# Embedding and first normalizations as one pipelined block, and two normalizations in a row as one pass, in a two-layer transformer on one Trainium2 core

**Trace summary.** How to read it: one execution, slowest core, us unless ns; L and a number is a source line. 1 busy time by engine, 2 the same in 40 slices (tenths; PEclk the granted TensorE clock), 3 DMA queues, 4 the chain that set the end, 5 groups by cost and what they waited for, 6 DMA issues and landing times. The chain is left out here.

```text
span 2984.0 us, 44686 instructions
## 1 busy us (share of the span) xinstructions
PE 2553.8 (86%) x16776; PEld 1466.0 (49%) x16776; DVE 1854.2 (62%) x3645; ACT 1308.9 (44%) x2520; POOL 448.2 (15%) x1172
## 2 busy tenths in 40 slices
PE   5678898898988578875876999999999999999567
PEld 4345566666665334434444555555555555555343
DVE  3645555555553578865775666666666666666444
ACT  0213444444444146662332555555555555555434
POOL 0233333333333212221000000000000000000000
PEclk9999999999999579996995999999999999999779
DMA  0370331132300232200000000000000000000000
GB/s 30 124 155 6 51 51 24 28 51 51 51 1 1 47 45 33 33 1 26 1 1 9 1 1 1 1 1 1 1 1 1 1 1 1 1 1 1 1 18 13
DMA packets 25405, 64.64 MB, mean 22 GB/s; under 512 B 12905, under 2 KB 13868, under 8 KB 20044
## 3 DMA queue, kind: packets, MB, share of 16 engines
q1 hardware_dynamic: 25196, 61.79, 10.6%
HBM read 30.13 MB, written 9.44 MB: 13 GB/s over the span
## 5 line engine op out<-in xcount | busy, mean ns | idle before, releaser
L1132 DVE TENSOR_REDUCE wide_part<-psum 128x1 f32<-128x512 f32 x1024 | 656.9, 683 | 104.6 <-PE psum L1115 99.0
L432 ACT ACTIVATE wide_probs<-psum 128x512 f32<-128x512 f32 x1024 | 528.6, 604 | 399.1 <-PE psum L1127 373.5
L399 PE MATMUL psum<-wide_probs,X 128*64 128x512 f32 x2048 | 495.7, 605 | 0.0
L959 DVE TENSOR_REDUCE relative_part<-psum 128x1 f32<-128x512 f32 x360 | 233.0, 686 | 119.0 <-PE psum L931 61.0
L1115 PE MATMUL psum<-XH,wide_QH 64*128 64x512 f32 x1024 | 240.8, 463 | 28.8 <-DVE wide_part L1132 28.1
L399 PEld LDWEIGHTS psum<-wide_probs,X 128*64 128x64 f32 x2048 | 124.2, 136 | 230.0 <-issue 148.8
L530 POOL TENSOR_TENSOR H<-H,wide_scaled 128x256 f32<-128x256 f32 x64 | 47.0, 734 | 1181.5 <-DVE wide_scaled L471 1181.5
L1123 PE MATMUL psum<-wide_QH,XH 64*128 64x512 f32 x512 | 201.4, 393 | 0.0
L1122 PE MATMUL psum<-wide_QH,XH 64*128 64x512 f32 x512 | 201.4, 393 | 0.0
L1126 PE MATMUL psum<-wide_QH,XL 64*128 64x512 f32 x512 | 200.7, 392 | 0.0
L1127 PE MATMUL psum<-wide_QH,XL 64*128 64x512 f32 x512 | 200.5, 392 | 0.0
(11 more groups left out here) (308 smaller groups left out, 5157.3 us busy)
## 6 DMA issues: line engine op xcount, KB each, us to landing
rel_L<-turned SPq DMA_DIRECT2D x32, 512.0 KB, 12.1
turned<-rconst_staged SPq DMA_DIRECT2D x32, 256.0 KB, 2.4
rel_Q<-rel_R SPq DMA_DIRECT2D x48, 128.0 KB, 5.5
rel_K<-rel_R SPq DMA_DIRECT2D x48, 128.0 KB, 6.3
causal_Q<-turned SPq DMA_DIRECT2D x42, 128.0 KB, 5.3
causal_K<-turned SPq DMA_DIRECT2D x18, 128.0 KB, 6.3
ids<-tokens_dram SPq DMA_DIRECT2D x1, 2048.0 KB
rconst_turn<-rel_turn_dram SPq DMA_DIRECT2D x1, 2048.0 KB, 10.5
```

The costliest lines, as they stand in the source:

```text
L399: last = nc.tensor.matmul(m.bank(O_BANK)[g * W:(g + 1) * W, seen:], ops.values_of(i.g, i.y * GROUP + r), probs[(i.cycle * GROUP + r) % AHE ...
L432: nc.scalar.activation(probs[n % AHEAD][:, seen:], m.bank(S0 + n % SBANKS)[:, seen:], ACT.Exp).then_inc(exp_done, 1)
L959: return nc.vector.tensor_reduce(out, bank, axis=AX.X, op=ALU.max)
L1132: ops.maximum = lambda i, r, bank, out: nc.vector.tensor_reduce(out, bank, axis=AX.X, op=ALU.max)
```

**Timings so far.**

| what | number |
|---|---|
| time, median of 3 runs (lowest, highest) | 2989.07 us (2987.51, 2994.81) |
| the profiled execution: its own time, and the span of its trace | 2985.76 us, 2984.0 us |
| busy share of the span: PE, DVE, ACT, POOL | 86%, 62%, 44%, 15% |
| two loads and the rounding ahead of the embedding | 0.81 to 3.7 us |
| embedding: first load issued, last copy to H ended | 3.98 to 62.1 us |
| first pair of normalizations, on DVE | 62.43 to 88.5 us |
| first load issue of the block behind it; first product of it | 88.97 us; 98.11 us |
| second pair (layer norm, then RMS norm with a weight), on DVE | 967.39 to 987.3 us |
| third pair (layer norm, then layer norm with gamma and beta), on DVE | 2801.77 to 2827.8 us |

**Reference program.**

```python
def _layernorm(x, axis=-1, eps=1e-05):
    m = jnp.mean(x, axis=axis, keepdims=True)
    v = jnp.var(x, axis=axis, keepdims=True)
    return (x - m) / jnp.sqrt(v + eps)

# embedding: token 0 has a zero row; every token gets a position row
tok_emb = token_W[sequence] * (sequence != 0)[..., None]
...             # the position is j - pad_num; a pad behind a separator gets no row
return tok_emb + pos_emb

# in _L0_attn_ref, on inputs that are already normalized
x = (inputs - mu) / jnp.sqrt(var + LN_EPS) * ln_gamma + ln_beta
# in _L0_ffn_ref
h = _rmsnorm(x, ln1_w)      # v * rsqrt(mean(v*v) + 1e-6) * w
# in _L1_ffn_ref
xn = (x - mu) * jax.lax.rsqrt(var + EPS) * gamma + beta

h = _L0_tok_ref(x, ...)
h = h + _L0_attn_ref(_layernorm(h), ...)
h = h + _L0_ffn_ref(_layernorm(h), ...)
h = h + _L1_attn_ref(_layernorm(h), ...)
h = h + _L1_ffn_ref(_layernorm(h), ...)
```

**Modification.** The blocks of the two loads, of the rounding, of the embedding and of the first pair of normalizations become one block. The token numbers come in four parts of 1024 tokens; partition 0 of the number tile, which no token matched before, is filled with -1 (1024 columns at a time, in the first sequence) or with a mask made on the chip (second sequence), and row 0 of the table, doubled for the two sequences, holds the position row: one product a tile remains. Each group of eight tiles then goes through ACT (copy, square, root) and DVE, one behind the other. The two normalizations are computed as one: with v the variance of the source, the second one's divisor is sqrt(v (1 + eps2) + eps1 eps2). `normalize_twice` does the same for the other two pairs on whole tiles, with the result of the first normalization as a third output where it is wanted.

```diff
-def embed(m, tokens, token_W, pe_rows, iota):
+def embed(m, a, X):
...
+            sp.dma_start(raw[:], ids_dram.rearrange("(o n) -> o n", o=1)).then_inc(raw_in, 16)
+            sp.dma_start(col[:], a["iota"]).then_inc(col_in, 16)
+            for g in range(GROUPS):
+                sp.dma_start(ids[1:P, columns(g)], ids_dram[columns(g)].partition_broadcast(P - 1)).then_inc(ids_in[g], 16)
+                if g < 2:
+                    sp.dma_start(ids[0:1, columns(g)], a["minus_one"]).then_inc(ids_in[g], 16)
+            for k in range(2):
+                sp.dma_start(table[k][1:VOCAB, :], a["token_W"][1:VOCAB, :]).then_inc(loaded, 16)
+                sp.dma_start(table[k][0:1, :], a["pe_rows"][:, k * D:(k + 1) * D]).then_inc(loaded, 16)
+            sp.dma_start(m.ident[:], a["ident"]).then_inc(loaded, 16)
+            for k, name in enumerate(("ln_gamma", "ln_beta")):
+                sp.dma_start(affine[:, k * D:(k + 1) * D], a[name].partition_broadcast(P)).then_inc(affine_in, 16)
...
+            pe.wait_ge(loaded, 16 * 5)
+            for t in range(NT):
+                g, j = t // GROUP_T, t % GROUP_T
+                if j == 0:
+                    pe.wait_ge(hot, g + 1)
+                last = nc.tensor.matmul(m.bank(g)[:, j * D:(j + 1) * D], onehot[:, t * P:(t + 1) * P], table[t // TPB][:], start=True,
+                                        stop=True)
+                if j == GROUP_T - 1:
+                    last.then_inc(summed, 1)
...
+            for g in range(GROUPS + 1):
+                if g < GROUPS:
+                    act.wait_ge(summed, g + 1)
+                    nc.scalar.activation(m.H[:, g * BANK:(g + 1) * BANK], m.bank(g), ACT.Copy).then_inc(kept, 1)
+                    act.wait_ge(centred, g + 1)
+                    nc.scalar.activation(square[:, g * BANK:(g + 1) * BANK], X[:, g * BANK:(g + 1) * BANK], ACT.Square).then_inc(squared, 1)
+                    act.wait_ge(spread, g + 1)
+                    nc.scalar.activation(of_tiles(root, g), of_tiles(var, g), ACT.Sqrt, bias=eps_col[:, 0:1],
+                                         scale=(1 + LN_EPS) / D).then_inc(rooted, 1)
...
+            def finish(g):
+                dve.wait_ge(rooted, g + 1)
+                done(nc.vector.reciprocal(of_tiles(root, g), of_tiles(root, g)))
+                done(nc.vector.tensor_tensor(of_group(X, g), of_group(X, g), bcast(of_tiles(root, g), shape, 2), ALU.mult))
+                dve.wait_ge(affine_in, 32)
+                done(nc.vector.tensor_tensor(of_group(X, g), of_group(X, g), bcast(affine[:, 0:D], shape, 1), ALU.mult))
+                done(nc.vector.tensor_tensor(of_group(X, g), of_group(X, g), bcast(affine[:, D:2 * D], shape, 1), ALU.add))
...
+            for g in range(GROUPS):
+                dve.wait_ge(ids_in[g], 32 if g < 2 else 16)
+                if g == 2:
+                    dve.wait_ge(marked, 2)
+                    nc.vector.tensor_tensor(is_sep[:], is_sep[:], is_pad[:], ALU.mult).then_inc(marked, 1)
+                    dve.wait_ge(marked, 3)
+                    nc.vector.tensor_scalar(ids[0:1, S:N], is_sep[:], 1.0, -1.0, ALU.mult, ALU.add).then_inc(marked, 1)
+                    dve.wait_ge(marked, 4)
+                nc.vector.tensor_scalar(onehot[:, columns(g)], ids[:, columns(g)], col[:, 0:1], None, ALU.is_equal).then_inc(hot, 1)
+            dve.wait_ge(loaded, 16 * 5)
+            nc.vector.tensor_copy(m.ident_r[:], m.ident[:])
+            for g in range(GROUPS):
+                dve.wait_ge(kept, g + 1)
+                done(nc.vector.tensor_reduce(of_tiles(sums, g), of_group(m.H, g), axis=AX.X, op=ALU.add))
+                done(nc.vector.tensor_scalar(of_tiles(means, g), of_tiles(sums, g), 1.0 / D, None, ALU.mult))
+                nc.vector.tensor_tensor(of_group(X, g), of_group(m.H, g), bcast(of_tiles(means, g), shape, 2), ALU.subtract).then_inc(centred, 1)
+                if g:
+                    finish(g - 1)
+                dve.wait_ge(squared, g + 1)
+                nc.vector.tensor_reduce(of_tiles(var, g), of_group(square, g), axis=AX.X, op=ALU.add).then_inc(spread, 1)
+            finish(GROUPS - 1)
+
+def normalize_twice(m, src, dst, eps, eps_again, gamma=None, beta=None, once=None):
...
+            nc.scalar.activation(root, var, ACT.Sqrt, bias=eps_col[:, 0:1], scale=(1 + eps_again) / D).then_inc(rooted, 1)
+            if once is not None:
+                nc.scalar.activation(root_once, var, ACT.Sqrt, bias=eps_col[:, 1:2], scale=1.0 / D).then_inc(rooted, 1)
...
+            dve.wait_ge(rooted, 1)
+            done(nc.vector.reciprocal(root, root))
+            if once is not None:
+                dve.wait_ge(rooted, 2)
+                done(nc.vector.reciprocal(root_once, root_once))
+                done(nc.vector.tensor_tensor(tiles(once), tiles(dst), bcast(root_once, shape, 2), ALU.mult))
+            if loads:
+                dve.wait_ge(loaded, 16 * len(loads))
+            for k in range(2):
+                last = nc.vector.tensor_tensor(in_half(dst, k), in_half(dst, k), of_half(root, k), ALU.mult)
+            done(last)
+            for j, _ in loads:
+                done(nc.vector.tensor_tensor(tiles(dst), tiles(dst), bcast(affine[:, j * D:(j + 1) * D], shape, 1),
+                                             ALU.mult if j == 0 else ALU.add))
...
-        load(m, [(m.ident[:], a["ident"]), (m.split[:], a["split"])])
-        rounded(m, [(m.ident_r[:], m.ident[:])])
-        embed(m, a["tokens"], a["token_W"], a["pe_rows"], a["iota"])
-        normalize(m, m.H, X, LN_EPS)
-        normalize(m, X, X, LN_EPS, gamma=a["ln_gamma"], beta=a["ln_beta"])
+        embed(m, a, X)
...
-        normalize(m, m.H, X, LN_EPS)
-        normalize(m, X, Y, RMS_EPS, mean=False, gamma=a["ln1_w"])
+        normalize_twice(m, m.H, Y, LN_EPS, RMS_EPS, gamma=a["ln1_w"], once=X)
...
-        normalize(m, m.H, X, LN_EPS)
-        normalize(m, X, X, LN_EPS, gamma=a["gamma1"], beta=a["beta1"])
+        normalize_twice(m, m.H, X, LN_EPS, LN_EPS, gamma=a["gamma1"], beta=a["beta1"])
```

More of the change, by code:

```diff
@@ L57, in tiles @@
     return t[:].rearrange("p (t c) -> p t c", t=k)
-def embed(m, tokens, token_W, pe_rows, iota):
+def embed(m, a, X):
     nc, tag = m.nc, m.stage("embed")
+    GROUP_T, GROUPS = BANK // D, NT * D // BANK
+    WIDE = GROUP_T * P
     with ExitStack() as c:
[L65 to L74, removed]
-        block = c.enter_context(nc.Block())
-        PER = BANK // D
+        ids = m.sbuf(tag + "_ids", [P, N], I32, c)
+        onehot = m.sbuf(tag + "_onehot", [P, N], F32, c)
+        table = [m.sbuf(f"{tag}_table{k}", [VOCAB, D], F32, c) for k in range(2)]
+        col, raw = m.sbuf(tag + "_iota", [P, 1], F32, c), m.sbuf(tag + "_raw", [1, N], I32, c)
+        is_sep, is_pad = (m.sbuf(tag + n, [1, S], F32, c) for n in ("_is_sep", "_is_pad"))
+        square, affine = m.sbuf(tag + "_square", [P, NT * D], F32, c), m.sbuf(tag + "_affine", [P, 2 * D], F32, c)
+        stat, eps_col = m.sbuf(tag + "_stat", [P, 4 * NT], F32, c), m.sbuf(tag + "_eps", [P, 1], F32, c)
+        sums, means, var, root = (stat[:, k * NT:(k + 1) * NT] for k in range(4))
+        raw_in, col_in, loaded, affine_in, marked, hot, summed, kept, centred, squared, spread, rooted, step = (
+            m.sem(tag + n) for n in ("_raw_in _col_in _loaded _affine_in _marked _hot _summed _kept _centred _squared _spread _rooted "
+                                     "_step").split())
+        ids_in = [m.sem(f"{tag}_ids_in{k}") for k in range(GROUPS)]
+        block = c.enter_context(nc.Block())
+        ids_dram = a["tokens"].rearrange("s b -> (s b)")
+        columns = lambda g: slice(g * WIDE, (g + 1) * WIDE)
+        of_group = lambda t, g: t[:, g * BANK:(g + 1) * BANK].rearrange("p (t c) -> p t c", c=D)
+        of_tiles = lambda t, g: t[:, g * GROUP_T:(g + 1) * GROUP_T]
+        shape = [P, GROUP_T, D]
@@ new lines, in _ @@
+            sp.dma_start(m.ident[:], a["ident"]).then_inc(loaded, 16)
+            for k, name in enumerate(("ln_gamma", "ln_beta")):
+                sp.dma_start(affine[:, k * D:(k + 1) * D], a[name].partition_broadcast(P)).then_inc(affine_in, 16)
+        @block.tensor
+        def _(pe):
+            pe.wait_ge(loaded, 16 * 5)
[7 more added lines that the diff above has]
+                    last.then_inc(summed, 1)
@@ new lines, in _ @@
+        @block.scalar
+        def _(act):
+            for g in range(GROUPS + 1):
[7 more added lines that the diff above has]
+                                         scale=(1 + LN_EPS) / D).then_inc(rooted, 1)
@@ L85, in _ @@
         @block.vector
         def _(dve):
[L87 to L115, removed]
+            n = 0
@@ new lines, in done @@
+            def done(instruction):
+                nonlocal n
+                n += 1
+                instruction.then_inc(step, 1)
+                dve.wait_ge(step, n)
+            def finish(g):
[5 more added lines that the diff above has]
```

(71 more changed lines are left out.)

**After the run.** The kernel needs nearly the same time, 0.37% more.

The changed kernel takes 2999.63 us (median of 7 runs, 2995.36 to 3007.65) where the kernel before takes 2987.54 us: the ratio is 1.0037, with a 95% interval of 1.0025 to 1.0050. It is slower by about 12 us in the medians.

| what | before | after |
|---|---|---|
| the profiled execution; the span of its trace | 2985.76 us; 2984.0 us | 2995.36 us; 2993.6 us |
| busy share of the span: PE, DVE, ACT, POOL | 86%, 62%, 44%, 15% | 84%, 61%, 44%, 15% |
| first product of the embedding | 21.88 us | 87.22 us |
| first load issue of the block behind the front | 88.97 us | 114.80 us |
| second pair, first DVE operation to the next block's first issue | 967.39 to 987.79 us | 992.69 to 1008.85 us |

A forecast was written before the change was run, and what follows sets the result against it. Nothing overlaps where the change acts, as blocks end on barriers, so every microsecond cut comes off the end: 51 us in the front, 11 in the third pair, 4.4 in the second, 66 us in all, giving 2923 us (range 2904 to 2938).

The forecast's parts named there:

- the landing of the loads: Front: about fifteen issues at some 0.45 us each let the tables land at 10.5 us, with a spread of 3 us.
- What the front does behind its loads: Embedding: 32 products take 19.7 us, DVE keeps up, about 7.3 us follow; next block's loads at about 38 us, not 89.
- The later pairs: Second and third pair of normalizations: one pass cuts 4.4 us of 20 and 11 us of 26.
- The clock: Products behind the front: faster pace some 170 us of work later gives back over 66 us, ending at 3000; slower: 0.01.

**Why the prediction was wrong.**

It forecast 2923 us, with a range of 2904 to 2938: 66 us less than the 2989.07 us known then. The kernel came out at 2999.63 us, about 12 us slower than the kernel before (2987.54 us). The main cause is one step of the sum, the landing of the loads: the products of the embedding were to start at 10.5 us and started at 87.2 us. These 76.7 us are about all of the distance from 2923 to 2999.6.

*The loads.* The step said that about fifteen DMA issues of some 0.45 us each would bring the tables, and all that stands ahead of them, onto the chip by 10.5 us. It took the pace of the kernel before (2 MB of token numbers in 7.5 us) for a load that had changed its shape: partition 0 is now filled separately, so the numbers go to 127 partitions instead of 128. The trace after shows such loads at the pace of a single one of the 16 DMA engines (26 GB/s and a DMA share of 0.06, a sixteenth, for 82 us, where the 128 rows had 284 GB/s and 0.76). Two runs show that this is the cause: the changed kernel with each of those loads issued as 112 and 15 rows took 2929.4 us, inside the forecast range, and the kernel before with its load cut into one row and 127 rows took 3060.1 us instead of 2989.0. A smaller part of the step was off too: with the loads split the products still started at 16.7 us and not at 10.5, and these 6.2 us are about the distance from 2923 to 2929.4.

The Trainium skill states the rule in the page "DMA: Bandwidth & Descriptors", section "Why a DMA increments its semaphore by 16 and not by 1": the number of engines that a DMA uses is the largest one up to 16 that divides the size of the slowest dimension (that is longer than 1) of both its source and its destination, so that 128 partitions use 16 and 127 use 1. The traces agree: the share is 0.06 for 127 rows, and 112 and 15 rows together are quick again.

*What the front does behind its loads.* Two statements were wrong and cancelled, by luck. The 32 products that remain were to take 19.7 us, at 0.6 us each; they took 13.9 us, 0.43 us each. The 0.6 us was the pitch of products over 128 rows and over one row in turn, and did not hold for the first kind alone. DVE was to keep up with PE; instead ACT and DVE set the pace, with 5.48 us from one group's copy to the next (95.36, 100.84, 106.33 us). In ACT's program the copy of a group stands behind the root of the group ahead (100.84 us behind 100.64); that root waits for a sum on DVE that stands behind four operations for a still earlier group. From the first product to the next block's first load this makes 27.6 us, where the forecast had 27.5, so the agreement bears out neither statement.

*The later pairs.* Right: 10.8 us and 4.2 us in the trace, forecast 11 and 4.4, and with this part alone the kernel took 2974.7 us against 2989.0.

*The clock.* The step from the slow to the fast pace of the next block's products (778 to about 470 ns for 512 columns) was named as the way to a slower kernel: it might come some 170 us of work later and end the kernel at 3000 us. It played no part, and that the kernel ended at 2999.6 us is chance. The step lies some 137 to 139 us behind that block's first product in the kernel before (98.1 and about 235 us) and in the changed one (122.8 and about 260 us), and likewise where the loads were split (52.2 and about 191 us). It moves with the block. Two groups of the changed kernel on either side of the step (255 to 260 us, then 260 to 270 us; busy us, mean ns of one):

```profile
L1028 PE MATMUL psum<-rel_K,rel_Q 64*128 64x512 f32 x2 | 0.8, 778 | 0.9 <-DVE relative_part L1059 0.9
...
L1028 PE MATMUL psum<-rel_K,rel_Q 64*128 64x512 f32 x6 | 1.8, 463 | 1.5 <-DVE relative_part L1059 0.9 <-DVE relative_part L1060 0.7
```

Nor was that price worked out: no row gives the 170 us, and 170 us of products at 776 ns each take 67 us more than the same products at 470 ns, which would end at 2990 us. (The step is told here by the products' durations, because the column of the granted clock reads 1.00 up to it as well as behind it in the kernel before: the trace's record of that clock begins only at 238.4 us.)

**What to carry to other kernels.**

A load's pace belongs to its shape, not to its bytes: when an edit takes one row off a 128-row load, read the DMA share of the new load before anything else is built on it. Where 127 rows are left, issue them as two loads: 112 and 15 rows brought the kernel from 2999.6 to 2929.4 us here. To load all 128 rows and let an engine overwrite the one that is to differ is another way, which no run tried. And when a wait names the last of several loads, look for the slow one ahead of it in the same queue.

**What the hardware showed that was not expected.**

The issue of a DMA is not always short. In the front of the kernel before an issue took 0.33 to 0.44 us. Behind a load of 127 rows, at a sixteenth of the DMA engines, the issue of a 4 KB load took 19.07 us and that of the table 19.76 us. In the kernel before with its load cut into one row and 127 rows, the issue of the table took 35.20 us, although the table was loaded into 128 rows there. So behind such a load the issuing engine was held up too, and with it the loads that came later in its program.

A product over 128 rows with 64 columns came every 0.43 us when only such products followed each other, and every 0.62 us when each was followed by a product over a single row (64 products in 39.4 us). With the single-row products gone, 25.5 of 39.4 us went, and not half: taking out a product over one row saved 0.8 us a tile, more than the 0.43 us that one over 128 rows takes by itself. Whether the single row is slow, or the change from one kind to the other, or that both added into the same sums, no run here tells.
